# Attention of four batches on one core: value products in 32-column blocks, score maxima shared by two engines, weight preparation on GpSimd

### Which function is being tuned?

```python
def _L0_xattn_ref(query, key_value, Wq, bq, Wk, bk, Wv, bv, Wo, bo):   # B=4, 512 queries, 154 keys
    H, D = 16, 8
    q, k, v = ...                                      # (B, H, tokens, 8)
    attn = jnp.einsum('bhqd,bhkd->bhqk', q, k) * D ** (-0.5)
    attn = jnp.clip(attn, -10000.0, 10000.0)
    attn = jax.nn.softmax(attn, axis=-1)
    attn = jnp.where(jnp.any(jnp.isnan(attn)), 1.0 / Nkv, attn)
    x = jnp.einsum('bhqk,bhkd->bqhd', attn, v)
    return x @ Wo + bo
# fp4_quant_dequant(w): blocks of 16, scale = max|w|/6, values rounded to a grid of 4-bit floats
# bitnet_linear: qW = sign(W) * (|W| > 0.5 * mean|W|)
```

### Which lines change?

- The value weights are 32 columns wide (2 heads' worth of 9 columns used, the rest zero). The four head tiles of a group are multiplied together at the fourth of them, each into its own 32 partitions of the PSUM bank; the tile of the last keys stays 128 columns wide. `probs` has 8 buffers in place of 4.
- The search takes 3 pairs a step in 11 steps, where it took 2.5 in 13. Of 32 pairs, 20 are copied by ACT into SBUF as bf16, and DVE finds their maxima from there by folding (154 to 78 to 40 to 20 columns, then a reduction), in two parts of 12 and 8. The maxima are raised by 1/256 of their size. The other 12 are reduced from PSUM as before.
- The first six score tiles of a batch subtract the maxima by a product with `sel` and `nT`, and don't need the rows that come by DMA. From step 11 on, the floors have two banks.
- `sel` comes as bf16 from the host, without ACT's conversion.
- The ternary weights are made by GpSimd during batch 0 and turned in the last batch; GpSimd does three of the operations on each 4-bit weight.
- The statistics of one batch are moved behind the last normalisation.

```diff
+            sp.dma_start(sel[:].rearrange("p n k -> p (n k)").bitcast(U16), a["c_sel"]).then_inc(sel_in, 16)
...
-            sp.dma_start(sel_f[:], a["c_sel"]).then_inc(sel_in, 16)
...
-    top = sb("top", [P, NT, 2, PR])
+    top, raised = sb("top", [P, NT * PR, 2]), sb("raised", [P, NT * PR, 2])
+    moved = sb("moved", [P, 2 * (NT * PR // 3), 2, KV], BF16)
+    folded = [sb(f"folded{n}", [P, 12, 2, n], BF16) for n in (78, 40, 20)]
...
-    W = 4
+    W = 8
...
-    OWN, REM = P + VW, P + G * VW
-    v_own, v_rem = sb("v_own", [P, 2, HALF * OWN]), sb("v_rem", [P, 2, 2 * REM])
+    CW = P // G
+    v_own, v_rem = sb("v_own", [P, H, CW]), sb("v_rem", [P, H, CW])
...
-    PER_TWO = 5
-    LAST = -(-2 * U // PER_TWO)
+    PER_TILE = 3
+    LAST = -(-U // PER_TILE)
     TURN = LAST + 3
+    OWN_ROWS = 6
+    N_MOVED = 2 * (U // PER_TILE)
+    N_READ = U - N_MOVED
+    FOLDS = ((0, 12), (12, N_MOVED))
+    FOLD_AT = {6: (0, 0), 7: (0, 1), 8: (0, 2), 9: (0, 3), 10: (1, 0)}
+    WIDTHS = (KV, 78, 40, 20)
+    RAISE = 2.0 ** -8
+    WEIGHT_AT = {0: (0, 0), 1: (0, 1), 2: (0, 2), 5: (0, 4), 6: (0, 5), 7: (0, 6),
+                 11: (1, 0), 12: (1, 1), 13: (1, 2), 15: (1, 4), 16: (1, 5), 17: (1, 6)}
...
     def searched(c):
 
-        return range(PER_TWO * c // 2, min(PER_TWO * (c + 1) // 2, U))
+        return range(PER_TILE * c, min(PER_TILE * (c + 1), U))
+
+    def by_scalar(u):
+
+        return u // PER_TILE < U // PER_TILE and u % PER_TILE < 2
+
+    def turn_of(u):
+
+        return sum(by_scalar(n) == by_scalar(u) for n in range(u))
...
+    def unit(u):
+
+        return turn_of(u) + (0 if by_scalar(u) else N_MOVED)
+
+    W_TURNS = {1 + 3 * n: n for n in range(-(-len(W_BLOCKS) // 4))}
...
     def floor_bank(c, following):
 
-        return ps_l[:] if following or c % 2 == 0 else ps_p[:, 0, :]
+        return ps_l[:] if single(c, following) or c % 2 == 0 else ps_p[:, 0, :]
+
+    def single(c, following):
+
+        return following and c < LAST
...
+            def ternary():
+                pool.wait_ge(neg_done, len(W_NAMES))
+                for k, n in enumerate(W_NAMES):
+                    at = slice(W_COLS[n][0], W_COLS[n][0] + W_COLS[n][1])
+                    nc.gpsimd.tensor_scalar(w[:, at], w[:, at], half_w[:, k:k + 1], None, ALU.is_gt).then_inc(pos_done, 1)
+                for k, n in enumerate(W_NAMES):
+                    at = slice(W_COLS[n][0], W_COLS[n][0] + W_COLS[n][1])
+                    pool.wait_ge(pos_done, k + 1)
+                    nc.gpsimd.tensor_tensor(w[:, at], w[:, at], neg_w[:, at], ALU.subtract).then_inc(w_q, 1)
+
+            def weight(n, w4):
+                p, k = w4.shape
+                big, inv = four_big[0:p, 0:k], four_inv[0:p, 0:k // QB]
+                pool.wait_ge(w_inv, n + 1)
+                nc.gpsimd.tensor_tensor(FourBits.blocks(w4), FourBits.blocks(w4), FourBits.spread(inv, w4), ALU.mult).then_inc(w_normed, 1)
+                pool.wait_ge(w_big, n + 1)
+                nc.gpsimd.tensor_tensor(w4, w4, big, ALU.subtract).then_inc(w_normed, 1)
+                pool.wait_ge(w_normed, 2 * n + 2)
+                FourBits.scaled(nc.gpsimd, w_scale[:], w4, w4).then_inc(ff_q, 1)
...
             rows(0)
+            own(0)
+            ternary()
             with pool.Fori(0, B - 1) as b:
-                own(b)
                 rows(b + 1)
-            own(B - 1)
+                own(b + 1)
+            for n, w4 in enumerate((w_gu[:].rearrange("p c d -> p (c d)"), w_dn[:])):
+                weight(n, w4)
             on_pool_next(pool, range(B - 1))
...
+                t, pr = divmod(unit(u), PR)
+                back = 2 if bank is None else len(first_banks)
                 if bank is None:
-                    pe.wait_ge(peaks_free, b * U + u + 1)
                     bank = ps_p[:, u % 2, :]
-                elif u >= len(first_banks):
-                    pe.wait_ge(peaks_free, 2 + u - len(first_banks) + 1)
+                if u >= back and by_scalar(u - back):
+                    pe.wait_ge(peaks_moved, b * N_MOVED + turn_of(u - back) + 1)
+                elif u >= back:
+                    pe.wait_ge(peaks_read, b * N_READ + turn_of(u - back) + 1)
...
             def score(b, c):
 
                 pe.wait_ge(probs_ready, b * N + c + 1)
+                if c == OWN_ROWS:
+                    pe.wait_ge(rows_in, (b + 1) * ROWS_IN)
+                    pe.wait_ge(rows_in_too, (b + 1) * ROWS_IN_TOO)
                 g, j = tiles[c]
+                own = c < OWN_ROWS
+                k = slice(0, ROWS if own else MROWS)
                 if j < G:
-                    last = nc.tensor.matmul(ps_s[:, c % 2, :], one(ks[:, bass.ds(b, 1), 2 * g + j // 2, j % 2, 0:KA]),
-                                            qs[:, 2 * g + j // 2, bass.ds(b * S, S)], start=True, stop=True)
+                    last = nc.tensor.matmul(ps_s[:, c % 2, :], one(ks[k, bass.ds(b, 1), 2 * g + j // 2, j % 2, 0:KA]),
+                                            qs[k, 2 * g + j // 2, bass.ds(b * S, S)], start=True, stop=not own)
                 else:
                     for o in range(2):
-                        last = nc.tensor.matmul(ps_s[:, c % 2, :], one(ks_rem[:, bass.ds(b, 1), 2 * g + o, :]),
-                                                qs[:, 2 * g + o, bass.ds(b * S, S)], start=(o == 0), stop=(o == 1))
+                        last = nc.tensor.matmul(ps_s[:, c % 2, :], one(ks_rem[k, bass.ds(b, 1), 2 * g + o, :]),
+                                                qs[k, 2 * g + o, bass.ds(b * S, S)], start=(o == 0), stop=(o == 1 and not own))
+                if own:
+                    last = nc.tensor.matmul(ps_s[:, c % 2, :], sel[0:STAT, 4 * g + j if j < G else H + g, :], nT[:], start=False, stop=True)
...
             def floor(b, c, following):
 
-                pe.wait_ge(probs_clamped, b * N + c + (1 if following else 0))
+                pe.wait_ge(probs_clamped, b * N + c + (1 if single(c, following) else 0))
+                if following and c == LAST:
+                    pe.wait_ge(peaks_read, (b + 2) * N_READ)
+                    pe.wait_ge(peaks_moved, (b + 2) * N_MOVED)
...
             def values(b, c):
-                pe.wait_ge(probs_clamped, b * N + c + 2)
-                if c == 0:
-                    pe.wait_ge(v_ready, b + 1)
                 g, j = tiles[c]
                 half, k = divmod(g, 2)
-                v = v_own[:, half, (G * k + j) * P:(G * k + j + 1) * P] if j < G else v_rem[:, half, k * P:(k + 1) * P]
-
-                nc.tensor.matmul(ps_o[:, half, :], v, probs[:, c % W, :], start=(c % TH == 0), stop=(c % TH == TH - 1)).then_inc(probs_used, 1)
+                if j < G - 1:
+                    return
+                pe.wait_ge(probs_clamped, b * N + c + 2)
+                if c == G - 1:
+                    pe.wait_ge(v_ready, b * 4 + 4)
+                if j == G:
+                    nc.tensor.matmul(ps_o[:, half, :], v_rem[:, G * g:G * g + G, :].rearrange("p j m -> p (j m)"), probs[:, c % W, :],
+                                     start=False, stop=(k == 1)).then_inc(probs_used, G + 1)
+                    return
+                for i in range(G):
+                    nc.tensor.matmul(ps_o[CW * i:CW * i + CW, half, :], v_own[:, G * g + i, :], probs[:, (c - j + i) % W, :], start=(k == 0), stop=False)
...
+            def turn_weights(n):
+                pe.wait_ge(w_q, len(W_NAMES))
+                if n:
+                    pe.wait_ge(wt_ready, n)
+                for j, (c, k) in enumerate(W_BLOCKS[4 * n:4 * n + 4]):
+                    last = nc.tensor.transpose(ps_p[0:k, 1, j * P:(j + 1) * P], w[:, c:c + k], ident[:])
+                last.then_inc(w_turned, 1)
+
             def begin(b):
 
-                pe.wait_ge(rows_in, (b + 1) * ROWS_IN)
-                pe.wait_ge(rows_in_too, (b + 1) * ROWS_IN_TOO)
+                pe.wait_ge(nT_ready, b + 1)
                 pe.wait_ge(lT_ready, b + 1)
                 score(b, 0)
                 score(b, 1)
...
+                    if not following and c in W_TURNS:
+                        turn_weights(W_TURNS[c])
                 if following:
                     begin(b + 1)
+                values(b, N - 1)
 
...
+            def move(b, u, bank=None):
+                act.wait_ge(peaks, b * U + u + 1)
+                if bank is None:
+                    bank = ps_p[:, u % 2, :]
+                nc.scalar.activation(moved[:, turn_of(u)].rearrange("p h k -> p (h k)"), bank[:, 0:2 * KV], ACT.Copy).then_inc(peaks_moved, 1)
...
+                    for u in searched(c) if following else ():
+                        if by_scalar(u):
+                            move(b + 1, u)
                     if not first and c == SUMS:
                         lift(b - 1, 1)
                     if not first and c == OUT_TURN + 2:
                         turned_output(b - 1)
-                    if following and c == LAST:
```

(127 more changed lines are left out.)

35 lines of the change are left out of this document (17 added, 18 removed).

### What does the profiler show before the change?

One profiled execution on the slowest core, in us unless ns is written; L12 is line 12 of the kernel. 1 busy time (PEld: TensorE's weight loads), 2 busy tenths in 40 slices (PEclk: granted clock), 3 DMA queues, 4 the chain that ended last, 5 costly groups with the idle time before them and its releaser, 6 DMA issues. The chain is left out here.

```text
span 647.0 us, 8880 instructions
## 1 busy us (share of the span) xinstructions
PE 482.0 (74%) x2520; PEld 322.2 (50%) x2520; DVE 440.6 (68%) x1076; ACT 214.5 (33%) x460; POOL 150.1 (23%) x159
## 2 busy tenths in 40 slices
PE   3358599899889935977732389653898799999990
PEld 2143333343434323654521265313754799999960
DVE  5779696885959856889967736597587354454444
ACT  1221333333333313332200155264221355455520
POOL 3346100000010012122212000002101676775320
PEclk9975699999999957668755559856599999999997
DMA  6579500000000000000000000000970111111023
GB/s 199 64 144 194 72 1 4 2 0 3 0 5 9 1 1 0 1 0 0 1 0 1 0 2 0 0 2 0 291 230 5 46 48 45 48 41 36 23 78 120
DMA packets 34742, 27.74 MB, mean 43 GB/s; under 512 B 11212, under 2 KB 30231, under 8 KB 34581
## 3 DMA queue, kind: packets, MB, share of 16 engines
q1 hardware_dynamic: 31957, 22.63, 15.2%
q0 software_dynamic: 2752, 4.73, 2.7%
HBM read 20.91 MB, written 6.70 MB: 43 GB/s over the span
## 5 line engine op out<-in xcount | busy, mean ns | idle before, releaser
L818 ACT ACTIVATE attend_probs<-attend_ps_s 128x512 f32<-128x512 f32 x80 | 47.1, 595 | 69.1 <-PE attend_ps_s L682 56.7
L922 DVE SCALAR_TENSOR_TENSOR attend_probs<-attend_probs,attend_ps_l 128x512 f32<-128x512 f32 x70 | 47.8, 683 | 29.5 <-PE attend_ps_l L695 17.8
L705 PE MATMUL attend_ps_o<-attend_probs,attend_v_own 128*128 128x512 f32 x128 | 65.8, 595 | 0.3 <-DVE attend_probs L922 0.2
L2038 DVE TENSOR_TENSOR experts_hT<-experts_sg,experts_ps_u 128x512 f32<-128x512 f32 x39 | 26.8, 688 | 57.1 <-ACT experts_sg L1872 57.1
L1801 PE MATMUL experts_ps_g<-experts_xT,experts_c 128*128 128x128 f32 x312 | 60.5, 276 | 3.2 <-DVE experts_c L2031 1.6
L1802 PE MATMUL experts_ps_u<-experts_xT,experts_c 128*128 128x128 f32 x312 | 60.3, 275 | 0.0
L877 DVE TENSOR_REDUCE attend_top<-attend_ps_p 128x2 f32<-128x308 f32 x112 | 50.6, 476 | 1.8 <-PE attend_ps_p L666 0.6
L1699 POOL DMA_INDIRECT experts_x_in<-normal_tokens,experts_x_at x39 | 38.0, 974 | 54.1 <-DVE experts_x_at L2025 42.5
L1801 PEld LDWEIGHTS experts_ps_g<-experts_xT,experts_c 128*128 128x128 f32 x312 | 47.3, 192 | 3.6 <-ACT experts_xT L1868 1.8
L1704 POOL DMA_INDIRECT outputs_by_rank<-experts_y_sb,experts_y_at x39 | 39.2, 1005 | 36.4 <-ACT experts_y_sb L1877 21.6
L1802 PEld LDWEIGHTS experts_ps_u<-experts_xT,experts_c 128*128 128x128 f32 x312 | 47.4, 192 | 0.0
(11 more groups left out here) (378 smaller groups left out, 1022.1 us busy)
## 6 DMA issues: line engine op xcount, KB each, us to landing
experts_w<-in_L_ffn_w_e SPq DMA_DIRECT2D x2, 2048.0 KB
att_qs<-q_pieces SPq DMA_DIRECT2D x24, 128.0 KB, 7.9
experts_w<-in_L_ffn_w_e SPq DMA_DIRECT2D x8, 256.0 KB
experts_back<-outputs_by_rank SPq DMA_DIRECT2D x8, 256.0 KB, 5.0
q_pieces<-project_qp SPq DMA_DIRECT2D x4, 384.0 KB, 6.8
att_sel_f<-in_c_sel SPq DMA_DIRECT2D x1, 1280.0 KB, 5.4
all_x_res<-in_x SPq DMA_DIRECT2D x4, 256.0 KB, 3.6
normal_tokens<-experts_xn SPq DMA_DIRECT2D x4, 256.0 KB, 3.5
```

Source lines behind the costliest of these rows:

```text
L705: nc.tensor.matmul(ps_o[:, half, :], v, probs[:, c % W, :], start=(c % TH == 0), stop=(c % TH == TH - 1)).then_inc(probs_used, 1)
L818: nc.scalar.activation(probs[:, c % W, :], ps_s[:, c % 2, :], ACT.Exp).then_inc(probs_ready, 1)
L922: nc.vector.scalar_tensor_tensor(probs[:, c % W, :], probs[:, c % W, :], 1.0, floor_bank(c, following), ALU.min, ALU.max).then_inc(probs_c ...
L2038: nc.vector.tensor_tensor(hT[:, r % R, :], sg[:, r % R, :], ps_u[:, r % 2, :], ALU.mult).then_inc(h_ready, 1)
```

### How fast was the old version?

| quantity | value |
|---|---|
| time, median of 3 runs | 651.55 us (650.9 to 651.65) |
| the profiled execution | 648.83 us |
| its span, from first to last instruction | 647.0 us |
| busy over the span: PE, DVE, ACT, GpSimd | 482.0, 440.6, 214.5, 150.1 us |
| 55 to 66 us (search of batch 0): PE, DVE, ACT, granted clock | 9.37, 10.81, 0.43 us, 0.50 |
| 66 to 78 us (ternary weights, first scores) | 6.35, 5.78, 5.62 us, 0.65 |
| 115 to 150 us (inside batch 1) | 32.00, 28.77, 12.38 us, 1.00 |
| 200 to 225 us (last batch) | 23.73, 21.90, 9.64 us, 1.00 |
| 300 to 450 us (later blocks) | 86.19, 107.24, 48.96 us, 0.66 |

### What happened to the run time?

Change in run time: -0.82%.

The changed kernel took 644.97 us (median of 4 runs, 644.04 to 645.61) against 651.25 us for the kernel before (median of 4, 650.9 to 651.65). The ratio is 0.9918, 95% interval 0.9897 to 0.9939: faster by 0.8%. The medians are 6.3 us apart, where 33 us were forecast. The profiled execution took 645.61 us with a span of 643.8 us (before 648.83 and 647.0), so the two traces differ by 3.2 us only; no trace shows where the other 3 us of the medians lie.

A forecast was written before the change was run, and what follows sets the result against it. DVE and PE, pacing each other in the searching batches, were the bound. Savings of 23 us there, 5.5 and 1.5 ahead, 3 in the last batch, 1.5 at the tail: 34.5, taken as 33, giving 618.5 us, range 604 to 636.

The forecast's parts named there:

- DVE and PE are both nearly full: In the three batches that search for their successor, DVE and PE pace each other; a batch lasts 40.5 us.
- Half of the narrow products' time: The four narrow value products of a group overlap at least partly in the array; half of their time is counted.
- Search steps fall only to 1.75 us: In each searching batch, 11 search steps take 1.75 us each, as bursts of narrow products delay floors and peaks.
- Folds cost some 6.5 us: DVE loses 20 of 32 reductions, 9.5 us a batch, but folds give back some 6.5 us, less if bf16 is faster.
- Nine others take 1.2 us: In each searching batch, the nine steps outside the search take 1.2 us each.
- With the travel of the rows hidden: The idle 3.92 us while the maxima's rows travel is hidden; a batch takes about 31.5 us, saving 9 in each of two.
- 5.5 us from the ternary work and 1.5 us from the divided search: Ahead of the loop, DVE's ternary work, transposes and copies leave the path, saving 5.5 us; the divided search saves 1.5 us.
- The strongest adverse case: Narrow products don't overlap, PE's granted clock falls to 0.5, batches exceed 40.5 us: 660 us; chance of a slower kernel 0.05.
- Batch 3 and the tail: The last batch loses some 5 us of DVE work but gains the transposes: 3 us saved, and 1.5 us at the tail.

### Why was the prediction wrong?

**The main cause.** The time fell by 6.3 us (651.3 to 645.0) because the narrow value products relieve PE. Alone they give at least as much by the medians: with them as the only edit the kernel took 642.0 us against 650.1. The intervals of the two kernels overlap. The rest of the change cancelled itself or cost a little. Its largest cost is the folds: without them the changed kernel took 635.3 us, 9.6 us less by the ratios to the kernel before, while undoing the whole route through ScalarE (all 32 reductions on DVE) left the time at 645.8 us.

**Where the forecast was lost.** In the trace the next block starts at 233.3 us, where 201 us were forecast. Of these 32.3 us the late start of batch 0 has 8.6, batch 0 itself 10.9, and batches 1 and 2 have 14.8 together; batch 3 and the tail give 2.0 us back.

**"DVE and PE are both nearly full" held.** In the search of batch 2 they were busy 24.3 and 25.0 of 27.3 us. With PE alone relieved, to 20.5 us in a search, DVE was busy 23.8 of 26.5 us, and the search shrank by 0.8 us.

**"Half of the narrow products' time" was too careful.** Eight instructions for four heads take 1.07 us together, one wide product 1.13 us. The Trainium skill says in *TensorE: Matmul & The Clock Gate*, Part 3, that products into separate groups of 32 columns run at the same time, 2.38 times as fast with three of them. The trace agrees, with four and in f32.

**"Search steps fall only to 1.75 us" failed.** They took 2.13 us in batch 2, 4.1 us more than forecast over 11 steps, and as much in batch 1. I had taken work off both engines and assumed that the step follows. It doesn't: DVE was busy 17.6 and PE 20.2 of 23.4 us, and each stands in its own order of work before something of the other. In the whole of batch 2 DVE idled 4.6 us before its reductions and 4.0 us before floors, 3.1 us of this at the start of the batch. A third PSUM bank for the pairs gave 1.4 us a batch, no folds 1.5 us. What sets the remaining 2.0 us a step was not isolated; work bunched into single steps is the likeliest (one step with the normalisation of the last batch takes 3.8 us, one with a fold and an addition 2.7 us), but no run tested it.

**"Folds cost some 6.5 us" a batch was on the safe side:** they took 4.9 us of DVE. 3.8 us are the maxima of two operands, where 6.5 us is their cost at the assumed rate, and 1.1 us the two reductions behind them. What was missed is where they stand.

**"Nine others take 1.2 us" failed; this step cost most.** In batch 2 they took 1.69 us, (11.34 + 3.87) / 9, which is 4.4 us more than forecast. In batches 1 and 0 it was 5.1 and 6.2 us more. The last folds and the negation stand between two clamps: the clamps of steps 11 and 12 of batch 1 start 2.65 us apart, where the kernel without folds has 1.25. Two clamps on, the splitting of the maxima and the normalisation stand between clamps that start 3.1 us apart, folds or not. Without the folds, and with the clock up, eight of the nine steps of batch 2 took 9.53 us, 1.19 us each as forecast; the ninth is the edge to the next batch, 3.87 us. So the size failed by the folds and by the edge. The prediction's own prices, 11 steps of 1.75 us and nine of 1.2, add up to 30.05 us and not to its 31.5 us; the 1.45 us between them don't cover that edge. Together with the search this made batches 1 and 2 give 3.0 us instead of 18.

**"With the travel of the rows hidden" failed.** The DMA is off the path, but from the last clamp of a batch to the first of the next it still takes 3.8 to 3.9 us (before 3.4 to 3.9 us). The idle 3.92 us of ACT had been read as the travel of the rows. PE waited for the rows only 0.7 us, and was at value products of the old batch before that. Now PE has 1.0 us of value products, 1.3 us of score products, of which half are new, and 1.0 us for the last keys ahead of the floor that DVE needs. A short wait for DMA and a queue on PE became a longer queue on PE.

**"5.5 us from the ternary work and 1.5 us from the divided search" failed, the second by its sign.** The first score started at 75.7 us, as before at 75.9. From the first use of the maxima on ACT to that score it took 7.7 us, where it had been 10.0 us. Only 2.3 us were gained, because PE also waited for the queries of batches 2 and 3, whose load ends just before. With that wait moved behind batch 0 it took 4.7 us, which is 5.3 of the 5.5 us. The divided search took 15.55 us instead of 13.4; with the folds left out it took 10.8 us. So the folds cost more there than sharing the search saved.

**The strongest adverse case came true in half.** I named a falling clock as the way to a slower kernel, but tied it to products that do not overlap. They overlap, and the clock was low where PE had stood: 0.50 until nearly 92 us, where the kernel before had 1.00 from 76 us on. With unread products in the gap the clock was 1.00 from 74 us, and the 11 search steps of batch 0 took 20.1 us instead of 25.0. That is 4.8 of the 6.1 us by which batch 0 was longer than in the kernel before. The Trainium skill says in *TensorE: Matmul & The Clock Gate*, Part 1, that "the default state is throttled, and activity releases the throttle"; by that rule, taking the transposes away from the gap costs clock behind it, and the trace agrees.

**Batch 3 and the tail: the sign held, the reason in part by luck.** 4.5 us were forecast, 6.7 us measured. The 3 us of batch 3 were booked to DVE's work on the 4-bit weights. But the value blocks alone, with all of that work left on DVE and the transposes in their old place, took batch 3 from 29.3 to 25.8 us, and the whole change to 25.4 us. So the narrow products on PE bought it. The tail gave 2.7 us for the 1.5 us forecast.

### What carries over to other kernels?

Work taken off two engines that pace each other is no sum: the step shortens only if the waits between them shorten, so follow one step's order of work, with the bursts and the work that stands alone between two hand-overs, before a price per step is set, and give the edge between two rounds a price of its own. An idle time on one engine is not the length of the transfer behind it; look at what the engine in between was doing. When filler work is moved out of a gap, look at what else the gap was covering (here a load that ended at the same moment) and at TensorE's clock behind it. Test the parts of a bundled change one by one: here one part was worth more, by the medians, than all together, though the intervals overlap.

### What did the runs show of the hardware?

- Four f32 products with 32 columns of weights, 512 columns wide each, took 1.07 us together, as one of 128 columns (1.13 us).
- A bf16 maximum of two SBUF operands took 1.12 us for 1,872 elements, about half the time per element of the f32 products of two operands (1.21 us for 1,024).
- The same instruction took 1.80 us ahead of batch 0, while GpSimd ran its comparisons from SBUF, and 1.12 us in the three batches, where GpSimd was idle. No run here took GpSimd away from that place. In the same search, once GpSimd's comparisons had ended (63.15 us), the next of these maxima (1,248 elements) took 0.80 us, as in the batches. The Trainium skill's page *SBUF — State Buffer*, "Who interferes with whom", says that a DVE instruction with two SBUF inputs contends with a GpSimd instruction that reads SBUF. The trace agrees with that in 1.80 against 1.12 us.
- The granted clock fell to 0.50 in the middle of steady work once PE had less to do. In the changed kernel this happened at the end of each searching batch, where PE was busy 1.74 of 4 us (144 to 148 us) just before, and in the kernel with the value blocks alone within a search. Executions of that last kernel ran from 640.2 to 647.7 us; that the clock makes the difference is likely, but only one of them has a trace.
